# Three spreads of the last part as one stage, with the next third split beside the present one's products

**Profile.** One profiled execution on the slowest core, in us unless ns is written; L12 is line 12 of the kernel. 1 busy time (PEld: TensorE's weight loads), 2 busy tenths in 40 slices (PEclk: granted clock), 3 DMA queues, 4 the chain that ended last, 5 costly groups with the idle time before them and its releaser, 6 DMA issues. The chain is left out here.

```text
span 5727.1 us, 187973 instructions
## 1 busy us (share of the span) xinstructions
PE 4227.5 (74%) x78577; PEld 3558.0 (62%) x78577; DVE 3781.4 (66%) x9024; ACT 2668.1 (47%) x8230; POOL 2690.5 (47%) x2711
## 2 busy tenths in 40 slices
PE   6677776652666648985997799599838756978887
PEld 3333443331555538984996699489725745977786
DVE  6555565554999967985996799489758436445244
ACT  3222222211666647984996699489700324101310
POOL 2666666675766626772774477277620430000000
PEclk7555556655999969996997899699858877988897
DMA  9222222224776746644662665366444525000000
GB/s 353 53 56 56 59 57 57 56 65 103 187 206 184 198 112 171 177 131 105 176 175 68 162 177 165 71 175 178 111 55 158 184 78 214 3 9 4 4 4 10
DMA packets 523731, 653.70 MB, mean 114 GB/s; under 512 B 321088, under 2 KB 349188, under 8 KB 519637
## 3 DMA queue, kind: packets, MB, share of 16 engines
q1 hardware_dynamic: 486165, 591.29, 36.8%
q0 software_dynamic: 34176, 48.89, 3.7%
q10 hardware_dynamic: 2496, 0.98, 0.1%
HBM read 460.88 MB, written 180.09 MB: 112 GB/s over the span
## 5 line engine op out<-in xcount | busy, mean ns | idle before, releaser
L299 POOL DMA_INDIRECT edges<-sb_bk_rec,sb_bk_pos x782 | 791.0, 1011 | 504.6 <-issue 225.3
L1644 ACT ACTIVATE sb_at_val<-banks,sb_at_prob 128x49 f32<-128x49 f32 x3800 | 778.8, 347 | 32.3 <-PE banks L1569 25.5
L1692 DVE CUSTOM_DVE_ANT_0 sb_at_left<-banks,sb_at_others 128x512 f32<-128x512 f32 x1000 | 643.7, 659 | 96.3 <-PE banks L1550 89.8
L1529 PE MATMUL banks<-sb_near,sb_at_hotT_d 128*128 128x49 bf16 x11100 | 621.9, 185 | 35.8 <-issue 10.8
L1531 PE MATMUL banks<-sb_queryp,sb_at_hotT_s 128*128 128x49 bf16 x11400 | 637.3, 185 | 9.4 <-issue 9.1
L1529 PEld LDWEIGHTS banks<-sb_near,sb_at_hotT_d 128*128 128x128 fp8e4 x11100 | 567.3, 96 | 44.0 <-issue 33.9
L1531 PEld LDWEIGHTS banks<-sb_queryp,sb_at_hotT_s 128*128 128x128 fp8e4 x11400 | 563.2, 96 | 12.7 <-issue 11.6
L1486 POOL TENSOR_TENSOR sb_at_key<-sb_at_key,sb_at_attr 128x400 f32<-128x400 f32 (+1 forms) x400 | 373.2, 933 | 358.3 <-ACT sb_at_key L1617 341.4
L1627 ACT ACTIVATE sb_at_others<-sb_at_hotT_s,sb_at_minus_big 128x1536 bf16<-128x1536 fp8e4 (+2 forms) x400 | 534.0, 1335 | 2.7 <-DVE sb_at_tops L1692 2.7
L1493 POOL TENSOR_TENSOR sb_at_val<-sb_at_val 128x490 f32<-128x490 f32 (+1 forms) x400 | 387.5, 969 | 65.8 <-ACT sb_at_val L1644 64.4
L1495 POOL TENSOR_TENSOR sb_at_val<-sb_at_val 128x490 f32<-128x490 f32 (+1 forms) x400 | 386.0, 965 | 31.4
(11 more groups left out here) (743 smaller groups left out, 10660.7 us busy)
## 6 DMA issues: line engine op xcount, KB each, us to landing
edges<-sb_pad SPq DMA_DIRECT2D x95, 460.0 KB
sb_gt_rec<-edges SPq DMA_DIRECT2D x25, 1748.0 KB
sb_at_attr<-attr SPq DMA_DIRECT2D x100, 400.0 KB
sb_at_attr<-attr SPq DMA_DIRECT2D x100, 360.0 KB
sb_at_hot_s<-rows_src SPq DMA_DIRECT2D x100, 320.0 KB, 3.7
sb_we_hotT<-rows_dst_t SPq DMA_DIRECT2D x52, 592.0 KB, 3.9
sb_at_hotT_s<-rows_src_t SPq DMA_DIRECT2D x96, 320.0 KB, 3.5
sb_at_hotT_d<-rows_dst_t SPq DMA_DIRECT2D x96, 320.0 KB, 3.2
```

Of the source, the lines that this page charges most:

```text
L299: pool.indirect_dma_start(list1, bass.IndirectOffsetOnAxis(pos[:, t:t + 1], 0), rec[:, k, j, :], None).then_inc(sent[k], 16)
L1529: pe.matmul(ps[:, 0, H1 * j:H1 * j + H1], where, what, start=(n == 0), stop=(n == 2))
L1644: ins = act.mul(val[:, v % VB, j, 0, :], ps[:, 5, H1 * j:H1 * j + H1], prob[:, i % 2, k:k + 1])
L1692: dve.tensor_tensor_reduce(left[:, x % 2, 0:n], ps[:, 3 + x % 2, 0:n], others[:, w % 2, ks[0] - first:ks[-1] + 1 - first, :].rearrange("p ...
```

**Timings so far.**

| what | us |
|---|---|
| median of 3 runs | 5735.73 (5726.5 to 5742.05) |
| the profiled execution | 5728.73 |
| its span | 5727.1 |

**Reference program.**

```python
def gcn_conv(x, W, b, src, dst, n):
    h = x @ W
    loop = jnp.arange(n, dtype=src.dtype)
    s = jnp.concatenate([src, loop])
    d = jnp.concatenate([dst, loop])
    deg = jax.ops.segment_sum(jnp.ones_like(d, dtype=h.dtype), d, num_segments=n)
    dinv = jnp.where(deg > 0, jax.lax.rsqrt(deg), 0.0)
    norm = dinv[s] * dinv[d]
    out = jax.ops.segment_sum(h[s] * norm[:, None], d, num_segments=n)
    return out + b
...
h = relu(batchnorm(gcn_conv(x, W_in, b_in, src, dst, n), g_in, be_in))        # 48 -> 144
te1 = relu(t @ Wt1 + bt1)
h = batchnorm(relu(gcn_conv(h, Wc1, bc1, src, dst, n) + te1), g1, be1)        # 144 -> 432
te2 = relu(t @ Wt2 + bt2)
h = batchnorm(relu(gcn_conv(h, Wc2, bc2, src, dst, n) + te2), g2, be2)        # 432 -> 144
return relu(batchnorm(gcn_conv(h, W_out, b_out, src, dst, n), g_out, be_out)) # 144 -> 48
```

**Change tried.** The six stages become two, `conv1` and `conv2`, each a call of the new class `Columns` that goes through its three thirds in one stage. There are two sets of parts: the thirds 0 and 2 use one in new memory, the third 1 one that lies in two buffers that are free at that time. VectorE and ScalarE split third `t + 1` while TensorE makes the products of third `t`, between the ends of its last four groups of blocks. In each third TensorE makes the first four groups' products of each of the first seven destination blocks in turn, and then the two last groups' products of all seven. The batch norm beside the products keeps its operations; its second column sum is placed before destination block 11 in place of 14.

```diff
+class Columns:
+    GROUPS = [range(0, 5), range(5, 10), range(10, 14), range(14, 19), range(19, 24), range(24, NB)]
+    AHEAD, EARLY, SUM_AT = 7, 4, (7, 11)
+    def __init__(self, nc, ps, C, dinv, many, left, y, rows, other_scaled, other_parts):
+        self.nc, self.ps, self.C, self.dinv, self.many, self.left, self.y = nc, ps, C, dinv, many, left, y
+        self.rows, self.other_scaled, self.other_parts = rows, other_scaled, other_parts
+    def __call__(self, name, norms, loads, late=()):
+        with ExitStack() as ctx:
+            m = Memory(self.nc, ctx)
+            self.parts = m.sb(f"{name}_parts", [P, NB + 1, 3, H], BF16)
+            self.scaled = (m.sb(f"{name}_scaled", [P, NB, H]), self.other_scaled)
+            self.left.room(m, name)
+            self.run(name, norms(m), loads, late)
+    def row(self, t, s):
+        if t % 2 == 0:
+            return self.parts[:, s]
+        for (a, b), v in zip(((0, 14), (14, 24)), self.other_parts):
+            if a <= s < b:
+                return v[:, s - a]
+        return self.parts[:, NB]
+    def part(self, t, bs, n):
+        a, b = bs[0], bs[-1] + 1
+        if t % 2 == 0:
+            return self.parts[:, a:b, n, :]
+        if a == NB - 1:
+            return self.parts[:, NB:NB + 1, n, :]
+        at, v = (0, self.other_parts[0]) if b <= 14 else (14, self.other_parts[1])
+        return v[:, a - at:b - at, n, :]
...
+            @block.scalar
+            def _(act):
+                def split_rows(t):
+                    for n, bs in enumerate(GROUPS):
+                        x = NG * t + n
+                        act.wait_ge(s_scaled, x + 1)
+                        if t >= 2:
+                            act.wait_ge(s_summed, NB * (t - 1))
+                        act.copy(self.part(t, bs, 0), high(scaled(t, bs))).then_inc(s_upper, 1)
+                        act.wait_ge(s_rest, x + 1)
+                        act.copy(self.part(t, bs, 1), high(of(t, bs))).then_inc(s_upper, 1)
+                split_rows(0)
+                for t in range(COUNT):
+                    if t in norms:
+                        norms[t].root(act)
+                    if t + 1 < COUNT:
+                        split_rows(t + 1)
+            @block.vector
+            def _(dve):
+                link = Link(dve, s_step)
+                def split_rows(t, n):
+                    x, bs = NG * t + n, GROUPS[n]
+                    o, r = scaled(t, bs), of(t, bs)
+                    dve.tensor_tensor(o, r, bc(dinv[:, bs[0]:bs[-1] + 1], H), ALU.mult).then_inc(s_scaled, 1)
+                    dve.wait_ge(s_scaled, x + 1)
+                    dve.tensor_tensor(r, o, high(o), ALU.subtract).then_inc(s_rest, 1)
+                    dve.wait_ge(s_rest, x + 1)
+                    if t >= 2:
+                        dve.wait_ge(s_summed, NB * (t - 1))
+                    dve.tensor_tensor(self.part(t, bs, 2), r, high(r), ALU.subtract).then_inc(s_last, 1)
...
+                def end(t, n):
+                    bs = GROUPS[n]
+                    for d in bs:
+                        x = NB * t + d
+                        dve.wait_ge(s_summed, x + 1)
+                        dve.tensor_reduce(y[:, d, H * t:H * t + H], ps[:, x % AHEAD, 0:3 * H].rearrange("p (k f) -> p f k", f=H), AX,
+                                          ALU.add).then_inc(s_added, 1)
+                    dve.wait_ge(s_added, NB * t + bs[-1] + 1)
+                    o = of(t, bs)
+                    link(dve.tensor_tensor(o, o, scaled(t, bs), ALU.add))
+                    link(dve.tensor_tensor(o, o, bc(dinv[:, bs[0]:bs[-1] + 1], H), ALU.mult))
+                for n in range(NG):
+                    split_rows(0, n)
+                for t in range(COUNT):
+                    norm = norms.get(t)
+                    dve.wait_ge(s_last, NG * (t + 1))
+                    dve.wait_ge(s_upper, 2 * NG * (t + 1))
+                    rarely(t)
+                    if norm:
+                        norm.begin(dve)
+                    for n in range(NG):
+                        end(t, n)
+                        if norm and n == 0:
+                            norm.centre(dve)
+                            norm.sums(dve, norm.sq)
+                        if norm and n == 2:
+                            norm.scale(dve)
+                            norm.end(dve)
+                        if t + 1 < COUNT and n >= 2:
+                            for k in ((0, 1), (2, 3), (4,), (5,))[n - 2]:
+                                split_rows(t + 1, k)
+            @block.tensor
+            def _(pe):
+                def rows(t):
+                    return lambda s: self.row(t, s).rearrange("p k f -> p (k f)")
+                def product(t, s, d):
+                    return pe.matmul(ps[:, (NB * t + d) % AHEAD, 0:3 * H], C[:, s, P * d:P * d + P], rows(t)(s), start=(s == 0),
+                                     stop=(s == NB - 1))
+                def split_is(t, n):
+                    pe.wait_ge(s_last, NG * t + n + 1)
+                    pe.wait_ge(s_upper, 2 * (NG * t + n + 1))
+                for t in range(COUNT):
+                    for d in range(AHEAD):
+                        if t:
+                            pe.wait_ge(s_added, NB * t + d - AHEAD + 1)
+                        for n in range(EARLY):
+                            if d == 0:
+                                split_is(t, n)
+                            for s in GROUPS[n]:
+                                product(t, s, d)
+                    for n in range(EARLY, NG):
+                        split_is(t, n)
+                        for d in range(AHEAD):
+                            for s in GROUPS[n]:
+                                ins = product(t, s, d)
+                            if n == NG - 1:
+                                ins.then_inc(s_summed, 1)
+                    with needed(pe, many):
+                        left.products(pe, ps[:, 7, 0:3 * H], rows(t), *of_left[t])
+                    for d in range(AHEAD, NB):
+                        if t in norms and d in self.SUM_AT:
+                            norms[t].total(pe, self.SUM_AT.index(d))
+                        pe.wait_ge(s_added, NB * t + d - AHEAD + 1)
+                        for s in range(NB):
+                            ins = product(t, s, d)
+                        ins.then_inc(s_summed, 1)
...
@@ -3580,8 +3762,8 @@
     def norm(name, i, y, sq, **relus):
         batch_norm(nc, c, ps, name, y, sq, rows[i][:, 1, :], rows[i][:, 2, :], before=rows[i][:, 0, :], **relus)
 
-    def beside(ctx, name, i, j, names, **relus):
-        return Norm(c, ps, Memory(nc, ctx), f"{name}{j}", columns(y[:], j), tmp[:], rows[i], loads(j, names), **relus)
+    def beside(m, name, i, j, names, **relus):
+        return Norm(c, ps, m, f"{name}{j}", columns(y[:], j), tmp[:], rows[i], loads(j, names), **relus)
 
     time_rows(nc, ps, a, te)
     te1, te2 = te[0, 0:C9], te[0, C9:]
@@ -3595,19 +3777,16 @@
     spread("conv_in", h[:], tmp[:], more=[(rows[0][:, n, :], v) for n, v in enumerate(loads(0, of_in))])
     stream(nc, c, ps, "in_w", tmp[:], w_in[:], y[:], spare)
     norm("bn_in", 0, columns(y[:], 0), tmp[:], relu_after=True)
-    for j in range(C3 // H):
-        with ExitStack() as ctx:
-            following = beside(ctx, "bn_in", (j + 1) % 2, j + 1, of_in, relu_after=True) if j + 1 < C3 // H else None
-            spread(f"conv1_{j}", columns(y[:], j), columns(y[:], j), norm=following, more=weights.pairs(0) if following is None else ())
+    of_rows = lambda v, n: v.bitcast(BF16).rearrange("p (s k f) -> p s k f", s=n, k=3)
+    spreads = Columns(nc, ps, spread.C, spread.dinv, spread.many, spread.left, y, rows, h,
+                      (of_rows(spare[:, 0:14 * 3 * H // 2], 14), of_rows(behind[:, 6 * H + C3:6 * H + C3 + 10 * 3 * H // 2], 10)))
+    spreads("conv1", lambda m: {t: beside(m, "bn_in", (t + 1) % 2, t + 1, of_in, relu_after=True) for t in range(2)}, weights.pairs(0))
     with ExitStack() as ctx:
         t = Memory(nc, ctx)
         z = t.sb("mixed", [P, NB, C3])
         wide_layer(nc, c, t, ps, y[:], wide, z[:], weights, spare)
-    for j in range(C3 // H):
-        with ExitStack() as ctx:
-            done = beside(ctx, "bn2", (j + 1) % 2, j - 1, of_2, relu_before=True) if j else None
-            last = [(rows[0][:, n, :], v) for n, v in enumerate(loads(j, of_2))] + halves(w_out, a["W_out"]) if j == 2 else []
-            spread(f"conv2_{j}", columns(y[:], j), columns(y[:], j), norm=done, more=last)
+    spreads("conv2", lambda m: {t: beside(m, "bn2", (t + 1) % 2, t - 1, of_2, relu_before=True) for t in (1, 2)}, halves(w_out, a["W_out"]),
+            [(rows[0][:, n, :], v) for n, v in enumerate(loads(2, of_2))])
     norm("bn2", 0, columns(y[:], 2), tmp[:], relu_before=True)
     stream(nc, c, ps, "out_w", y[:], w_out[:], h[:], spare)
```

(45 more changed lines are left out.)

**After the run.** New time over old: 0.9965, so close to no change.

Over 7 runs each the changed kernel took 5714.69 us (5705.83 to 5723.67) and the kernel before 5735.73 us (5726.5 to 5756.6): 21.0 us less, ratio 0.9965, 95% interval 0.9949 to 0.9982. That is 0.35% faster, and the interval allows 0.18 to 0.51%, 10 to 29 us. The spans of the two profiled executions are 5727.1 and 5704.2 us.

The account below looks back on a forecast made before the run. TensorE was taken to set the pace in the two groups of three spreads, 625 products per spread. 18.8 + 7.7 - 3 - 4 = 19.5 us less, taken as 18.5 for small new waits: 5717 us, range 5706 to 5729.

Parts of the forecast that it names:

- 18.8 us of idle time: Starts of the four later spreads: TensorE idles 4.59 to 5.05 us each until new parts are split; all should vanish.
- the pace behind the pauses: Products after the pauses and conv1's whole last spread: slow running, 2.8 + 1.5 + 1.4 + 2.0 = 7.7 us, should vanish.
- slower case: Normed thirds: VectorE's single queue releases banks late, TensorE runs at 79.6 ns a product; near 5757 us; slower given 0.04.
- small new waits: Whole change: allowance that lowered the summed gain of 19.5 us to the 18.5 us taken.
- the start of a group: Each group's first third: split by sets of rows, TensorE unbroken only from the fourth; costs 1.5 us per group, 3 in all.
- the earlier column sum: Batch norm's second total, moved from row 14 to 11: TensorE waits some 1 us in each of four thirds, 4 us.

**Why the prediction was right in kind and charged two costs too high.**

**The main cause.** The changed kernel is 21.0 us faster (5714.69 against 5735.73), because TensorE no longer rests when one third's products end and the next third's begin. In the traces the two groups of spreads became 23.6 us shorter (278.5 in place of 302.1). The four turns had lost 18.8 us of idle time, and 7.4 us by which the products behind each rest had taken longer at half clock (175 products up to 13.93 us, where 11.10 is usual); no idle time and a clock of 1.00 stand there now. With the split alone moved behind the present third, in the one stage and with both sets of parts, the two groups took 30.8 us more, 29.6 of it at the turns, and the kernel was as slow as the kernel before (ratio 1.0008, 0.9995 to 1.0021). So the merged stage without its barriers is not what gains; the early split is.

**The slow stretch belongs to the rest.** The prediction put 7.7 us to the pace behind the pauses and said that it would vanish with them. It did, and was 7.4: conv1's last spread had lost 1.1 us and not 1.5 (40.55 us before, 39.49 now). That the rest brings it, and not the split beside the first products or the barrier, was shown in both directions: rests of 5.3 us put into the changed kernel, with all parts ready, cost 21.3 us of waits and 9.1 us of clock; and 22 useless products in each rest of the kernel before took 6.1 us off the products behind the four rests, which started as late as before.

**No new waits on VectorE.** The prediction's slower case, that VectorE with norm and splits in one queue would release banks late, did not come. It had the first four groups of the next third split 4 us ahead of the turn, and TensorE shows no wait for a bank in the rows of any turn. The 1 us that the forecast kept for small new waits was not needed.

**Mis-sized: the start of a group.** The prediction charged 1.5 us to each group because TensorE now runs unbroken only from the fourth split on. Measured from VectorE's first operation, the first seven blocks' products in conv1 were done after 16.29 us (5191.57 to 5207.86) and before after 16.11 (5190.05 to 5206.16), 0.18 us more; the whole first third of conv2 took 0.53 us more (44.60 against 44.07). That is 0.7 us in place of 3. The step that failed was to count the late unbroken run as lost at full pace: TensorE starts such a group at half clock anyway (granted clock 0.50 from the first product on, in both kernels). The products now begin 1.42 us behind VectorE's first operation in place of 2.60, and both kernels reach full clock about 8 us behind it. These two rows show the stretch of conv1 in which the clock came back (window, length, busy time of TensorE with its products, granted clock, share of DMA and GB/s), before and then in the changed kernel:

```profile
5197.10:5198.60 1.50, 1.50 (x20) 0.69 0.00 0
```

```profile
5198.90:5200.40 1.50, 1.50 (x23) 0.87 0.00 0
```

The size is not sure, since that moment moves between executions. In the other traces of kernels with the new start conv1's piece took 16.25 to 17.51 us and conv2's 44.58 to 45.12; in the kernel before with useless products in its rests, which has the old start, they took 15.85 and 44.59. The means of all six traces give 1.3 us for both groups, still under half of the 3.

**Mis-sized: the earlier column sum.** The batch norm's second sum moved from block 14 to block 11, and 1 us of waiting was charged to each of four thirds. The order was right: TensorE does arrive first. But it waits only 0.36 us, since the norm's sum ended 7.3 us behind the first bank (5207.68 to 5215.01), not 8. From the first column sum to its last product, conv1's first third took 29.72 us where it took 29.14 before: 0.58 us for each such break with its idle time, 2.3 in all in place of 4.

**The sum.** 18.8 + 7.4 - 0.7 - 2.3 = 23.2 us, against 23.6 in the two groups. Their ends take another 0.2 (0.12 each). On the other side each of the four rests had cost a little more than its idle time: the last product of a run stands in the rows with 0.23 us, where products in a run begin 0.06 apart, an estimate of 0.7 us for the four. With both the sum is 23.7. The two costs (4.0 us too much) and the 1 us kept for new waits explain why the forecast of 18.5 us was under both the groups' 23.6 and the measured 21.0 us; in the time of the whole program, with its interval of 10 to 29 us, that difference can't be told, and its nearness to the forecast shows nothing about the two terms.

**What to carry to other kernels.**

Where stages of the same kind follow one another and the next one's inputs don't hang on the present one's results, prepare them beside the present work: merging the stages with the split left behind the present work gained nothing here. A rest of TensorE can cost more than its length (on average 3.9 us for 2.5 and 7.6 for 5.3 in this kernel), so price it with the products behind it, by comparing their time with that of the same products in mid-run. And a start that is slow already can hide other delays, as the 3 us charged here and the 0.7 to 1.3 measured show: do not charge them at full pace.

**What the hardware showed that was not expected.**

The clock fell after the rest, not always in it. Behind rests of 2.5 us, put into the changed kernel, TensorE resumed at 1.00 and in conv1's two turns went to 0.50 about a microsecond later, for some 3 us, while products ran without a gap. In conv2's first turn the clock stayed at 1.00 and the rest cost 2.7 us; in its second it came out at 0.50. At the eight turns with rests of 4.6 to 5.3 us, in the kernel before and with the long rests put in, it came out at 0.50 each time. In the kernel before, with useless products in its rests, 2.00 us of true rest were left: in conv1's second spread 12 useless products then ran at 1.00 and the clock fell to 0.60 and 0.50 behind them; in conv1's third the useless products themselves ran at 0.52 and 0.50; in conv2's second it stayed at 1.00 throughout, and the 175 products took 11.11 us.

The clock of a stage that nobody touched can move the time by more than half of the effect that is studied. The layer between the two groups has the same instructions in all kernels. In the changed kernel, and then in that with rests of 5.3 us put in, its window was (busy times of PE, PEld, DVE, ACT and POOL, then the granted clock):

```profile
5319.45:5446.78 127.33, 99.57 (x564) 83.66 (x564) 24.80 (x63) 70.72 (x232) 0.00 (x0) 0.85 0.02 4
```

```profile
5348.43:5488.24 139.81, 112.44 (x564) 91.72 (x565) 24.83 (x63) 71.91 (x232) 0.00 (x0) 0.76 0.02 3
```

12.5 us more at a clock of 0.76 in place of 0.85, with TensorE on the path. In the other four kernels it took 127.4 to 129.6 us. What set this one apart was not tried; it is why the kernels are compared by the windows around the edit.
